# Typed graph layers on one core: one-hot tiles converted two slots ahead, and built right behind the products

## The chip, the cores and the metric

The kernel runs on 1 core of one Trainium2 chip. Its time is the device time of one execution in microseconds. TensorE is called PE below, VectorE DVE, ScalarE ACT, GpSimd POOL and SyncE SP, as in the profile.

## What is computed

A graph of 3125 nodes with 128 features and 50000 edges sorted by target passes through two typed attention layers, a mixing of their outputs, and then an attention layer and a feed-forward part. The change touches the two typed layers alone. Cut to one of them:

```
def hgt_layer(x, src, dst, ntype, etype, Wk, Wq, Wv, Wa, W_att, W_msg, pri, skip):
    k = typed_linear(x, ntype, Wk).reshape(n, H, DH)
    q = typed_linear(x, ntype, Wq).reshape(n, H, DH)
    v = typed_linear(x, ntype, Wv).reshape(n, H, DH)
    kw = edge_typed(k[src], etype, W_att)
    mv = edge_typed(v[src], etype, W_msg)
    a = (kw * q[dst]).sum(-1) * pri.T[etype] / np.sqrt(DH)
    ex = jnp.exp(a - segment_max(a, dst)[dst])
    att = ex / segment_sum(ex, dst)[dst]
    agg = segment_sum(att[:, :, None] * mv, dst)
    h_a = typed_linear(agg.reshape(n, H * DH), ntype, Wa)
    sk = jax.nn.sigmoid(skip)[ntype][:, None]
    return h_a * sk + x * (1.0 - sk)
```

## The kernel before

Nodes lie in 25 blocks of 128, edges in tiles of 128, four tiles to a quad, 98 quads. Since edges are sorted by target, a tile meets only a few blocks; each pair of a tile and a block is a step, and QUAD_STEPS lists them by quad. A prologue makes a table of keys and messages for each node and relation. Then `stream_layer` runs once for each typed layer. Every engine has one program of its own, written out in full, and they meet at semaphores only.

In a layer POOL gathers, quad after quad from the last to the first, the table rows of each edge into `ring`, which holds 15 quads (line 2129). It may refill a place once the sums of its old quad are made. For every quad:

- `mark` (DVE, line 2262) compares the edges' near targets with a row of node numbers and gives the one-hot tiles of the quad's steps in two bytes, `oh`, a ring of 88 tiles. Only layer 0 does this (`tables` is true there); it also stores the marks in memory, and layer 1 loads them.
- `turn` (PE, line 2142) transposes them, and `keep_turned` (ACT, line 2401) copies the result to `oht`. `expand` (PE, line 2150) multiplies it with the nodes' queries, so each edge has its target's row in `near_rows`.
- `multiply` (DVE, line 2272) takes the products with the gathered keys, and `reduce` (DVE, line 2278) their sums per head, the scores.

Beside the quads run side stages, and `make_plan` fixes their order. It numbers time in slots, four to a quad n (4n to 4n+3), and gives every stage a slot; each engine goes through the slots in order and does in each what is its part. Within a slot the stages heat, sum and weigh come first. For each of the 21 groups of targets the stages are scores (PE transposes, DVE scans, lines 2283 to 2299), ends, back (DVE's second scans, lines 2308 to 2317), raise (ACT's exponent, line 2409) and probs. Then `weigh` (DVE, line 2323) multiplies the gathered messages. A block's messages are summed in items, one quad by one block, 165 in a layer: `heat` (ACT, line 2428) copies the item's one-hot tiles from two bytes to four, into `hot`, which has three buffers (HOTS), and `sum` (PE, line 2188) multiplies them with the weighed messages. Behind a block's last item follow divide, turn_sums (ACT line 2434), update, renew, root (ACT, lines 2438 and 2439: a square root and an exponent on a small column, each with a load of its function table) and normalise. In layer 0 the tables of the next layer are made from the new block: mask (line 2444), turn_nodes, project, keep_kvq (line 2453) and relations.

The waits around the change are these. A heat waits for its marks and for the sum of three items before, and the sum waits for the heat:

```
wait(act, added, n - HOTS + 1)
s.copy(hot[:, n % HOTS, 0:t1 - t0 + 1, :], oh[:, first:first + t1 - t0 + 1, :]).then_inc(heated, 1)
...
pe.wait_ge(weighed, PART_AT[k, GROUPS_OF[k].hi // QUAD - q] + 1)
pe.wait_ge(heated, n + 1)
```

A mark waits until the tiles that lay at its place are heated, turned and stored. `check_plan` holds the order to that.

In layer 1 the buffers of `hot` and the products lie in the weights' tensor, so the profile names them layer_weights there.

Of the kernel before, what the change touches and what calls it, by code (L numbers as in the profile page):

```python
# [134 lines left out]
def place(q):  # L135

    return QUADS - 1 - q
# [28 lines left out]
def spread(ap, axis, n):  # L166

    shape = list(ap.shape)
    shape.insert(axis, n)
    return ap.unsqueeze(axis).to_broadcast(shape)  # L170


def wait(eng, sem, count):

    if not isinstance(count, int) or count > 0:
        eng.wait_ge(sem, count)
# [1343 lines left out]
def make_plan(tables):  # L1520


    at = {}

    def put(u, *stage):
        at.setdefault(u, []).append(stage)

    soften = weigh = adding = half0 = half1 = 0
    renewed = {}
    for k, grp in enumerate(GROUPS_OF):  # L1530
        u = max(4 * (place(grp.lo // QUAD) + 1) + 2, soften, adding - 4)
        for name, d in SOFTEN:
            put(u + d, name, k)
        soften = u + 7
        weigh = max(u + 7, weigh)
        weighed = {}
        for i, (q, _, _) in enumerate(grp.parts()):
            put(weigh + i, "weigh", k, i)
            weighed[q] = weigh + i
        weigh += len(grp.parts())  # L1540
        for i, (b, q, _, _) in enumerate(grp.items()):
            adding = max(adding, weighed[q] + 2)
            if ITEM_AT[k, i] == BLOCK_STARTS[b] and b + 2 < BLOCKS:
                adding = max(adding, renewed[b + 2] + 1)
            put(adding - 1, "heat", k, i)
            put(adding, "sum", k, i)
            adding += 1
            if ITEM_AT[k, i] + 1 == BLOCK_ITEMS[b]:
                half0 = max(adding, half0)
                for name, d in SUMS_HALF:  # L1550
                    put(half0 + d, name, BLOCKS - 1 - b)
                renewed[b] = half0 + dict(SUMS_HALF)["renew"]
                half0 += 9
                if tables:
                    half1 = max(half0, half1)
                    for name, d in TABLES_HALF:
                        put(half1 + d, name, BLOCKS - 1 - b)
                    half1 += 12
    return {u: sorted(stages, key=lambda stage: stage[0] not in ("heat", "sum", "weigh")) for u, stages in at.items()}
# [41 lines left out]
def check_plan(plan):  # L1601


    slot = {s: u for u, stages in plan.items() for s in stages}
    for k, i, _, q, _, _ in ITEM_LIST:
        for later in range(QUADS):
            if OH_OLD[later] is not None and q >= OH_OLD[later]:
                assert slot["heat", k, i] <= 4 * (place(later) - 2) + 2
        if q >= SLOTS:
            assert slot["sum", k, i] <= 4 * (place(q - SLOTS) + 1)  # L1610

# [450 lines left out]
def stream_layer(nc, g, w, layer, x, y, tab_in, tab_out):  # L2062


    tables = tab_out is not None
    plan = make_plan(tables)
    last_slot = max(plan)
    check_plan(plan)
    K = len(GROUPS_OF)
    with Phase(nc, f"stream{layer}") as p:  # L2070
# [51 lines left out]
        with p.block() as block:  # L2122
# [129 lines left out]
            def _(dve):  # L2252
                v, ch = nc.vector, Chain(dve, chain)

                def mark(q):
                    start, n = QUAD_STEPS[q]
                    if OH_OLD[q] is not None:
                        dve.wait_ge(heated, QUAD_ITEMS[OH_OLD[q]])
                        dve.wait_ge(flipped, place(OH_OLD[q]) + 1)
                        for old in OH_OVER[q]:  # L2260
                            dve.wait_ge(oh_sent[place(old) % 4], 16 * (place(old) // 4 + 1))
                    v.tensor_tensor(oh[:, OH_AT[q]:OH_AT[q] + n, :], spread(w.near[:, start:start + n], 2, P),
                                    spread(g.iota_bf[:], 1, n), ALU.is_equal).then_inc(marked, 1)

                def multiply(q):
                    n = len(tiles_of(q))
                    at = at_ring(q * QUAD)
                    half = place(q) % 2
                    dve.wait_ge(expanded, place(q) + 1)
                    dve.wait_ge(gathered[q % SLOTS], filled(q))  # L2270
                    wait(dve, summed, place(q) - 1)
                    v.tensor_tensor(prod[:, half, 0:n], ring[:, at:at + n, D:2 * D], near_rows[half][:, 0:n, :], ALU.mult)\  # L2272
                        .then_inc(scored, 1)

                def reduce(q):
                    n = len(tiles_of(q))
                    dve.wait_ge(scored, place(q) + 1)
                    v.tensor_reduce(score[:, q * QUAD:q * QUAD + n, :],
                                    prod[:, place(q) % 2, 0:n].rearrange("p t (h d) -> p t h d", h=HEADS0), X, ALU.add).then_inc(summed, 1)
# [81 lines left out]
                def side(u):  # L2361
                    for s in plan.get(u, ()):
                        stage(*s)
# [10 lines left out]
                for n in range(QUADS + 1):  # L2374
                    q = QUADS - 1 - n
                    side(4 * n)
                    if n:
                        multiply(q + 1)
                    side(4 * n + 1)
                    if n:  # L2380
                        reduce(q + 1)
                    side(4 * n + 2)
                    if tables and q >= 2:
                        mark(q - 2)
                    side(4 * n + 3)
                for u in range(4 * (QUADS + 1), last_slot + 1):
                    side(u)
# [1477 lines left out]
```

## Time and profile before

| | us |
|---|---|
| median of 3 runs | 2731.74 |
| lowest and highest of them | 2728.34, 2732.08 |
| the profiled execution's own time | 2732.51 |
| its span, first to last instruction | 2730.8 |
| PE busy in the span | 1820.9 (67%) |
| DVE busy | 1577.5 (58%) |
| POOL busy | 1531.6 (56%) |
| ACT busy | 762.8 (28%) |

Times in the profile count from the start of the span. The two typed layers lie between 188 and 1356 us; the prologue stands before them, and the mixing, the last attention and the feed-forward part behind. A line of waits reads: engine, tile and line that waited, what it waited for, us in total, times, the longest. In a timeline a line has its start, its length, what it is, and in brackets the idle time before it with what ended it.

### The profile page before, as it was taken

How to read it: one execution, taken by the hardware profiler on the slowest of the kernel's cores; microseconds unless marked ns; L12 is line 12 of the kernel's file. 1: busy time of each engine (PE TensorE's matmuls, PEld its weight loads, DVE VectorE, ACT ScalarE, POOL GpSimd, SP SyncE). 2: the span in 40 equal slices, each digit the busy share in tenths (PEclk: the TensorE clock that was granted, in tenths of full speed). 3: DMA queues.
4: the chain of work that ended last, by engine and by line, in shares of the span. 5: the costliest groups of instructions: out<-in, count | busy, mean ns of one | idle time of the engine just before them, and what ended most of it. 6: DMA issues, size and time to landing. Idle time of an engine off the chain costs nothing. (4 is left out here: it accounts for less than half of the span.)

```text
span 2730.8 us, 42461 instructions
## 1 busy us (share of the span) xinstructions
PE 1820.9 (67%) x14821; PEld 1468.1 (54%) x14822; DVE 1577.5 (58%) x4150; ACT 762.8 (28%) x1803; POOL 1531.6 (56%) x1569
## 2 busy tenths in 40 slices
PE   5977888888875777775477565565556554431598
PEld 4756777677664767665411355454444333221597
DVE  6646777766764778765571677777753222221564
ACT  3434666555431454332254000000000000000122
POOL 0017766566646777777300477777757777777000
PEclk9987999989876888877699666656556655555799
DMA  4335655555525665655275488777733333221453
GB/s 162 151 145 180 198 188 186 167 170 176 174 89 180 186 192 174 182 166 158 93 251 162 116 208 221 189 204 197 182 90 113 98 93 90 87 81 63 158 186 109
DMA packets 252494, 424.34 MB, mean 155 GB/s; under 512 B 42588, under 2 KB 178762, under 8 KB 248682
## 3 DMA queue, kind: packets, MB, share of 16 engines
q1 hardware_dynamic: 185530, 243.19, 28.6%
q0 software_dynamic: 62560, 154.65, 20.4%
q10 hardware_dynamic: 4176, 23.62, 2.2%
q8 instruction: 125, 2.05, 0.3%
q14 instruction: 103, 0.84, 0.1%
HBM read 285.92 MB, written 135.37 MB: 154 GB/s over the span
## 5 line engine op out<-in xcount | busy, mean ns | idle before, releaser
L2129 POOL DMA_INDIRECT stream_ring<-rel_tab,rel_idx x391 | 404.7, 1035 | 381.5 <-issue 303.3
L2650 POOL DMA_INDIRECT attend_ring<-q_tab,src_idx x391 | 371.2, 949 | 323.1 <-POOLq L279 204.2
L2129 POOL DMA_INDIRECT stream_ring<-next_tab,rel_idx x391 | 379.3, 970 | 161.0 <-issue 115.1
L2661 POOL DMA_INDIRECT messages<-attend_ring,pos x391 | 376.3, 962 | 134.8 <-issue 125.6
L2150 PE MATMUL stream_near_rows<-q_parts,stream_oht 128*128 128x128 bf16 x3294 | 322.8, 243 | 45.8 <-DVE layer_weights L2272 25.0
L2150 PEld LDWEIGHTS stream_near_rows<-q_parts,stream_oht 128*128 128x128 bf16 x3294 | 261.1, 111 | 85.1 <-issue 61.2
L2708 PE MATMUL attend_vals<-v_parts_w,attend_oht 128*128 128x128 bf16 x1647 | 178.3, 298 | 164.0 <-DVE attend_ring L2850 163.9
L2850 DVE TENSOR_TENSOR attend_ring<-attend_vals,probs_w 128x512 f32<-128x512 f32 (+1 forms) x98 | 67.6, 690 | 354.9 <-DMA messages<-attend_ring,pos 334.6
L2708 PEld LDWEIGHTS attend_vals<-v_parts_w,attend_oht 128*128 128x128 bf16 x1647 | 158.4, 139 | 209.7 <-issue 209.0
L2708 PE MATMUL attend_near_rows<-q_parts_window,attend_oht 128*128 128x128 bf16 x1647 | 196.6, 287 | 39.6 <-DVE layer_weights L2811 36.8
L2188 PE MATMUL stream_sums<-stream_ring,layer_weights 128*128 128x132 f32 x1152 | 195.2, 318 | 34.6 <-DVE stream_ring L2323 18.8
L2188 PE MATMUL stream_sums<-stream_ring,stream_hot 128*128 128x132 f32 x1152 | 183.5, 304 | 27.3 <-ACT stream_hot L2428 22.2
L2188 PEld LDWEIGHTS stream_sums<-stream_ring,layer_weights 128*128 128x128 f32 x1152 | 169.2, 221 | 40.8 <-DVE stream_ring L2323 17.9
L2323 DVE TENSOR_TENSOR stream_ring<-stream_ring 128x512 f32<-128x512 f32 (+3 forms) x286 | 176.5, 641 | 16.1 <-ACT stream_ring L2417 16.1
L2188 PEld LDWEIGHTS stream_sums<-stream_ring,stream_hot 128*128 128x128 f32 x1152 | 158.2, 209 | 34.0 <-issue 20.6
L2708 PEld LDWEIGHTS attend_near_rows<-q_parts_window,attend_oht 128*128 128x128 bf16 x1647 | 147.4, 129 | 50.3 <-issue 35.3
L3128 PE MATMUL finish_sums<-finish_hot,finish_msgs 128*128 128x128 f32 x850 | 108.2, 278 | 57.3 <-DVE finish_hot L3061 57.3
L2986 ACT COPY attend_ring<-src 128x4 f32<-128x4 f32 (+1 forms) x98 | 18.8, 197 | 450.9 <-DMA messages<-attend_ring,pos 450.6
L2967 ACT ACTIVATE layer_weights<-layer_weights 128x128 f32<-128x128 f32 (+10 forms) x42 | 13.0, 310 | 436.1 <-DVE layer_weights L2880 436.0
L3128 PEld LDWEIGHTS finish_sums<-finish_hot,finish_msgs 128*128 128x128 f32 x850 | 103.6, 196 | 57.6 <-DVE finish_hot L3061 57.6
L2272 DVE TENSOR_TENSOR layer_weights<-stream_ring,stream_near_rows 128x512 f32<-128x512 f32 (+1 forms) x98 | 67.0, 684 | 116.7 <-DMA stream_ring<-next_tab,rel_idx 65.0
L2401 ACT COPY stream_oht<-stream_turned_oh 128x512 bf16<-128x512 bf16 (+5 forms) x98 | 73.9, 754 | 169.3 <-PE stream_turned_oh L2142 169.1
(327 smaller groups left out, 3655.3 us busy)
## 6 DMA issues: line engine op xcount, KB each, us to landing
messages<-zeros SPq DMA_DIRECT2D x85, 330.0 KB
finish_msgs<-messages SPq DMA_DIRECT2D x25, 1122.0 KB
edges_late_edges<-edge_attr SPq DMA_DIRECT2D x49, 512.0 KB
rel_tab<-prologue_tab SPq DMA_DIRECT2D x25, 768.0 KB, 3.2
next_tab<-layer_weights ACTq DMA_DIRECT2D x25, 768.0 KB
attend_oht<-by_node_marks SPq DMA_DIRECT2D x40, 256.0 KB
attend_oht<-by_node_marks SPq DMA_DIRECT2D x76, 128.0 KB
stream_ring<-rel_tab,rel_idx POOLq DMA_INDIRECT x391, 3.3
```

Source lines behind the costliest of these rows:

```text
L2129: nc.gpsimd.indirect_dma_start(out=ring[:, at_ring(t), 0:2 * D], out_offset=None, in_=tab_in, in_offset=bass.IndirectOffsetOnAxis(ap=g.rel ...
L2150: mm = t_.matmul(near_rows[place(q) % 2][:, at, :], oht[:, place(q) % sheets, k * P:(k + 1) * P], g.q_parts[:, b, a, :], start=(b == block ...
L2188: mm = t_.matmul(sums[c % 2][:, 0:D + HEADS0], hot[:, n % HOTS, t - t0, :], ring[:, at_ring(t), D:ROW], start=(first and t == t0), stop=(f ...
L2272: v.tensor_tensor(prod[:, half, 0:n], ring[:, at:at + n, D:2 * D], near_rows[half][:, 0:n, :], ALU.mult)\
L2323: v.tensor_tensor(rows(1), rows(0), spread(ring[:, at, 2 * D:ROW], 3, D // HEADS0), ALU.mult).then_inc(weighed, 1)
L2401: s.copy(oht[:, place(q) % 2, 0:n * P], turned_oh[:, 0:n * P]).then_inc(copied, 1)
L2650: nc.gpsimd.indirect_dma_start(out=ring[:, at_ring(t), :], out_offset=None, in_=g.q_tab, in_offset=bass.IndirectOffsetOnAxis(ap=g.src_idx[ ...
L2661: nc.gpsimd.indirect_dma_start(out=g.messages, out_offset=bass.IndirectOffsetOnAxis(ap=g.pos[:, t:t + 1], axis=0), in_=sent[:, slot, t % Q ...
L2708: mm = t_.matmul(rows[:, at, :], oht[:, seq % SHEETS, k * P:(k + 1) * P], parts[:, b, a, :], start=(b == blocks[0] and a == 0), stop=(b == ...
L2850: v.tensor_tensor(sent[:, slot, 0:n, 0:D].rearrange("p t (h d) -> p t h d", h=HEADS1), vals[m % 2][:, 0:n, :].rearrange("p t (h d) -> p t ...
L2986: s.copy(sent[:, slot, 0:n, D], g.src[:, q * QUAD:q * QUAD + n]).then_inc(named, 1)
L3128: mm = t_.matmul(sums[h][:, 0:P], msgs[:, n % LOADED_BLOCKS, t, 0:D], hot[:, h, t, :], start=(t == 0), stop=(t == SRC_TILES - 1))
```

## The change

The plan puts each heat two slots ahead of its sum instead of one. That holds for both typed layers. In layer 0 DVE makes the marks of the quad after the next directly behind the products of a quad, before the first side slot and the reduction; before, they stood behind the third side slot's work. The check of the plan is tightened by a slot.

```diff
--- before.py
+++ after.py
@@ -1542,7 +1542,7 @@
             adding = max(adding, weighed[q] + 2)
             if ITEM_AT[k, i] == BLOCK_STARTS[b] and b + 2 < BLOCKS:
                 adding = max(adding, renewed[b + 2] + 1)
-            put(adding - 1, "heat", k, i)
+            put(adding - 2, "heat", k, i)
             put(adding, "sum", k, i)
             adding += 1
             if ITEM_AT[k, i] + 1 == BLOCK_ITEMS[b]:
@@ -1605,7 +1605,7 @@
     for k, i, _, q, _, _ in ITEM_LIST:
         for later in range(QUADS):
             if OH_OLD[later] is not None and q >= OH_OLD[later]:
-                assert slot["heat", k, i] <= 4 * (place(later) - 2) + 2
+                assert slot["heat", k, i] <= 4 * (place(later) - 2) + 1
         if q >= SLOTS:
             assert slot["sum", k, i] <= 4 * (place(q - SLOTS) + 1)
 
@@ -2376,12 +2376,12 @@
                     side(4 * n)
                     if n:
                         multiply(q + 1)
+                    if tables and q >= 2:
+                        mark(q - 2)
                     side(4 * n + 1)
                     if n:
                         reduce(q + 1)
                     side(4 * n + 2)
-                    if tables and q >= 2:
-                        mark(q - 2)
                     side(4 * n + 3)
                 for u in range(4 * (QUADS + 1), last_slot + 1):
                     side(u)
```

On ACT, layer 0, around one root. The names are those of the tiles: stream_hot the marks in four bytes (heat), stream_oht the turned marks, stream_node_b what keep_kvq copies, stream_std the root. Before:

```order
L2434 COPY stream_aggt<-stream_sums 128x128
L2428 CAST stream_hot<-stream_oh 128x128
L2401 COPY stream_oht<-stream_turned_oh 128x640
L2428 CAST stream_hot<-stream_oh 128x512
L2438 ACT_TABLE_LOAD
L2438 ACTIVATE stream_std<-stream_mv,stream_eps 128x1
L2439 ACT_TABLE_LOAD
L2439 ACTIVATE stream_warm<-stream_warm 128x1
L2428 CAST stream_hot<-stream_oh 128x512 x2
L2428 CAST stream_hot<-stream_oh 128x128
L2444 ACTIVATE layer_weights<-xb,mask 128x128 x3
```

And now:

```order
L2434 COPY stream_aggt<-stream_sums 128x128
L2428 CAST stream_hot<-stream_oh 128x128
L2428 CAST stream_hot<-stream_oh 128x512
L2401 COPY stream_oht<-stream_turned_oh 128x640
L2428 CAST stream_hot<-stream_oh 128x512
L2438 ACT_TABLE_LOAD
L2438 ACTIVATE stream_std<-stream_mv,stream_eps 128x1
L2439 ACT_TABLE_LOAD
L2439 ACTIVATE stream_warm<-stream_warm 128x1
L2428 CAST stream_hot<-stream_oh 128x512
L2428 CAST stream_hot<-stream_oh 128x128
L2444 ACTIVATE layer_weights<-xb,mask 128x128 x3
```

One heat moved from behind the copy of the turned marks to ahead of it, and one from behind the root's loads to ahead of them.

On DVE, layer 0, around a group's second scans (lines 2308 to 2317). stream_oh are the marks in two bytes, stream_prod the products, rec the scores. Before:

```order
L2285 SCALAR_TENSOR_TENSOR stream_bw<-win_mask,stream_carry,stream_soft 100x128
L2312 TENSOR_TENSOR stream_fw<-stream_fw,stream_bw 100x128
L2317 TENSOR_TENSOR stream_fw<-stream_soft,stream_fw 100x128
L2262 TENSOR_TENSOR stream_oh<-win_near,iota_bf 128x896
L2272 TENSOR_TENSOR stream_prod<-stream_ring,stream_near_rows 128x512
L2278 TENSOR_REDUCE rec<-stream_prod 128x16
L2323 TENSOR_TENSOR stream_ring<-stream_ring 128x2x128
L2262 TENSOR_TENSOR stream_oh<-win_near,iota_bf 128x1024
```

And now:

```order
L2285 SCALAR_TENSOR_TENSOR stream_bw<-win_mask,stream_carry,stream_soft 100x128
L2312 TENSOR_TENSOR stream_fw<-stream_fw,stream_bw 100x128
L2317 TENSOR_TENSOR stream_fw<-stream_soft,stream_fw 100x128
L2272 TENSOR_TENSOR stream_prod<-stream_ring,stream_near_rows 128x512
L2262 TENSOR_TENSOR stream_oh<-win_near,iota_bf 128x1024
L2278 TENSOR_REDUCE rec<-stream_prod 128x16
L2323 TENSOR_TENSOR stream_ring<-stream_ring 128x2x128
L2323 TENSOR_TENSOR stream_ring<-stream_ring 128x4x128
```

The marks of 128x896 that stood behind the scans are no longer here: they were made behind the products before. Those of 128x1024 now stand ahead of the reduction and the weighing. The orders of PE, POOL and SP are the same as before.

## Rows read from the trace of the kernel before

**Rows 1.** Windows: length, busy PE, PEld, DVE, ACT, POOL (count), PE clock, DMA share, GB/s.
```profile
225.00:786.00 561.00, 469.52 (x4121) 401.00 (x4121) 412.90 (x993) 316.81 (x651) 377.21 (x366) 0.91 0.57 180
826.00:1326.00 500.00, 349.43 (x3056) 313.22 (x3056) 330.75 (x842) 176.64 (x347) 378.35 (x390) 0.78 0.58 175
```

**Rows 2.** Gathers of both layers: ns least/median/most, first and last start.
```profile
L2129 POOL DMA_INDIRECT stream_ring<-rel_tab,rel_idx x391: 941/946/3137, 190.8 to 785.8; - x196
L2129 POOL DMA_INDIRECT stream_ring<-next_tab,rel_idx x391: 942/946/2000, 828.9 to 1326.1; - x196
```

**Rows 3.** Waits of POOL, 225 to 786: us in total, times, longest.
```profile
POOL stream_ring L2129 <- PE stream_sums L2188: 78.2, 19, 14.3
```

**Rows 4.** Waits of PE, 225 to 786.
```profile
PE stream_sums L2188 <- ACT stream_hot L2428: 22.2, 23, 2.4
PE stream_turned_oh L2142 <- DVE stream_oh L2262: 20.3, 20, 2.5
PE stream_soft L2178 <- ACT stream_expo L2409: 12.8, 6, 4.6
PE stream_node_a L2216 <- ACT layer_weights L2453: 8.9, 11, 3.8
PE stream_node_a L2203 <- ACT layer_weights L2444: 4.8, 5, 1.3
PE stream_sums L2196 <- ACT stream_aggt L2434: 4.5, 9, 0.8
PE stream_soft L2168 <- DVE stream_picks L2299: 3.5, 4, 1.0
...
PE stream_soft L2163 <- DVE rec L2278: 1.9, 3, 1.1
```

**Rows 5.** Groups by line, whole span: busy us and mean ns.
```profile
L2428 ACT CAST stream_hot<-stream_oh 128x512 f32<-128x512 bf16 (+3 forms) x165 | 88.7, 569 | 8.9 <-PE stream_sums L2188 4.2 <-ACT layer_weights L2464 4.1 <-DVE stream_oh L2262 0.5
L2262 DVE TENSOR_TENSOR stream_oh<-win_near,iota_bf 128x512 bf16<-128x512 bf16 (+5 forms) x98 | 87.8, 897 | 0.1
```

**Rows 6.** Timeline of PE and ACT, 281 to 285, around one root.
```profile
280.79 1.28 ACT L2438 ACT_TABLE_LOAD   x1
...
282.08 0.29 ACT L2438 ACTIVATE stream_std<-stream_mv,stream_eps 128x1 f32<-128x1 f32 x1
...
282.39 1.28 ACT L2439 ACT_TABLE_LOAD   x1
...
283.80 1.32 ACT L2428 CAST stream_hot<-stream_oh 128x512 f32<-128x512 bf16 x3
...
284.54 1.14 PE L2188 MATMUL stream_sums<-stream_ring,stream_hot 128*128 128x132 f32 x8 [2.05 <-ACT stream_hot L2428]
```

**Rows 7.** The same at the last of the eight long waits, near 697.
```profile
697.32 1.66 PE L2188 MATMUL stream_sums<-stream_ring,stream_hot 128*128 128x132 f32 x6 [2.22 <-ACT stream_hot L2428]
```

**Rows 8.** Timeline around a late set of marks, 319 to 322.
```profile
320.36 1.08 DVE L2262 TENSOR_TENSOR stream_oh<-win_near,iota_bf 128x896 bf16<-128x896 bf16 x1
320.48 0.31 ACT L2409 ACTIVATE stream_expo<-stream_fw 100x128 f32<-100x128 f32 x1 [0.26 <-DVE stream_fw L2317]
...
321.50 0.56 PE L2142 MATMUL stream_turned_oh<-ident_bf,stream_oh 128*128 128x128 bf16 x7 [1.59 <-DVE stream_oh L2262]
```

**Rows 9.** Waits of DVE, 225 to 786.
```profile
DVE stream_fw L2283 <- PE stream_soft L2163: 21.4, 16, 3.2
```

**Rows 10.** Waits of PE, 188 to 225.
```profile
PE stream_turned_oh L2142 <- DVE stream_oh L2262: 15.7, 6, 12.0
```

**Rows 11.** Second layer, 826 to 1326: waits of POOL.
```profile
POOL stream_ring L2129 <- issue: 114.8, 377, 0.3
...
POOL stream_ring L2129 <- PE stream_sums L2188: 3.7, 12, 0.3
```

**Rows 12.** Second layer, 826 to 1326: waits of DVE.
```profile
DVE layer_weights L2272 <- DMA stream_ring<-next_tab,rel_idx: 65.0, 32, 7.3
```

**Rows 13.** Second layer, 826 to 1326: waits of ACT.
```profile
ACT layer_weights L2428 <- PE stream_sums L2188: 66.8, 62, 3.5
```
## The prediction, before the changed kernel had run

> **What bounds the kernel now.** The change touches the two typed layers only. Their gathers start from 190.8 to 785.8 us of the profile and from 828.9 to 1326.1 [rows 2]. I looked first at what holds the gathers on POOL, since they feed everything. In the middle of layer 0, from 225 to 786, POOL stands 78.2 us for the sums that free its ring [rows 3]. So gathers are not the bound there; the consumers are. The windows show them: PE is busy 469.5 of 561 us (84%), DVE 412.9 (74%), ACT 316.8 (56%) [rows 1]. None is full; PE, the fullest, idles 91.5 us in short waits for DVE and ACT. The largest are the two that the change addresses: 22.2 us in 23 waits for marks in four bytes, and 20.3 us in 20 waits of the turning transposes for marks in two bytes [rows 4]. In layer 1 it is otherwise. POOL is busy 378.4 us and spends 114.8 us between its instructions, together 493 of the 500 us, and waits 3.7 us for sums [rows 1, 11]. There the gathers are the bound: DVE waits 65.0 us for their data [rows 12]. What is saved on PE in layer 1 is hidden behind them.
>
> The unit of what follows is the slot. The 98 quads make 392 slots, and the gathers of layer 0 take 785.8 - 190.8 = 595 us [rows 2], 1.52 us each. In a quad n the slots are 4n to 4n+3.
>
> **Part 1, heats a slot earlier (both layers).** No instruction is added. ACT makes 165 heats of 0.57 us in each layer [rows 5], now two slots (3.0 us) ahead of their sum instead of one. Eight of the 23 waits are long, 1.60 to 2.40 us, 15.8 us together; each stands behind a root. The first shows how: ACT begins the root at 280.79 and can heat again at 283.80, so it is away for 3.01 us, twice a slot, and PE waits 2.05 us for the first heat behind it [rows 6]; the last is the same [rows 7]. With the next heat made ahead of the root, PE has one sum more to work on and each long wait shrinks by a slot. What is left of the eight is 3.6 us (each less 1.52, none below 0). The other fifteen, 6.4 us together, none over 1.2 us, go. Gross gain: 22.2 - 3.6 = 18.6 us.
>
> Against it: what stands behind the moved heat on ACT comes 0.57 us later wherever ACT was late already. PE meets a late ACT 25 times: 11 for projected rows (8.9 us), 5 for masked rows (4.8), 9 for the copied sums (4.5) [rows 4]. The least is nothing, the most 25 x 0.57 = 14.3 us. I take half of them, 12 x 0.57 = 6.8 us, because at several of these places the same number of heats still stands ahead. Net 11.8 us, between 4.3 and 18.6.
>
> The heat also has a wait of its own: its buffer must have been read by the sum of three items ago. 90 of the 162 items that have such a forerunner find its sum exactly three slots before their own. A heat there used to have two slots of distance from it and now has one. ACT in slot u then cannot pass PE's slot u-1, and root, exponent and copies queue behind it. Where ACT runs ahead this wait is large already: 66.8 us in layer 1 [rows 13]. In layer 0 it is 4.2 us over the whole layer [rows 5], and what ACT does in slot u mostly needs PE's slot u-1 or u anyway. I take nothing for it; as an upper bound it eats all of the gross gain (a rival below).
>
> On the root, the Trainium skill (ScalarE: Activation LUTs, section What ACT_TABLE_LOAD costs) says that a switch costs about 1283 ns for the load and 1380 ns of drain, 2.66 us together. The load's 1.28 us agrees; no drain shows, the activation starts at 282.08, right behind the load that began at 280.79 [rows 6]. With the page's figure a root would last some 5.8 us, a slot could not cover it, the eight long waits would stay, and the forecast would be near 2723 us. The measurement decides.
>
> **Part 2, marks right behind the products (layer 0).** One operation of 0.90 us on average [rows 5], 98 times, moves on DVE ahead of the first side slot, the reduction and the second side slot. PE needs it at the turn of the next quad, so it gains two slots, 3.0 us. The longest wait from 225 on is 2.5 us [rows 4], so all 20 go: gross 20.3 us. The 15.7 us before 225, 12.0 of them at once [rows 10], I leave out: there PE stands behind gathers that still fill the ring.
>
> Against it: the reduction and the stages of slots 4n+1 and 4n+2 come 0.90 us later. The first transpose and scans of 17 of the layer's 21 groups and the second scans of 20 stand in such slots, 37 places. One such place shows [rows 8]: the marks start at 320.36, behind the second scans, and PE waits 1.59 us for them, while ACT takes the scans' result at 320.48. With the marks first, the turn is early and the exponent may be late. I charge 0.90 for each of the 6 waits for an exponent (5.4 us) and half of that for each of the 4 + 3 waits for picks and scores (3.1 us) [rows 4]. The least is nothing, since DVE stands 21.4 us in 16 waits for the scores' transpose [rows 9], which is cover for marks; the most is 37 x 0.90 = 33.3 us. If that cover is gone, the charge rises towards it. Net 11.8 us, between -13.0 and 20.3.
>
> The marks' own conditions (the old marks heated, turned and stored) have cost DVE 0.1 us so far [rows 5]. The tightest three of 67 quads now wait for a heat of slot 4n+1; two slots earlier on DVE and one on ACT leaves them a margin near what it was. PE, POOL and SP keep their order. SP's store of the marks can leave earlier; nobody waits for it. I take nothing for these.
>
> **Sum.** 11.8 + 11.8 = 23.6 us. Not all reaches the end: PE comes sooner to things that DVE and ACT have not ready. Between half and all of it I take four fifths, as DVE idles a quarter of the stretch and can follow: 19 us. The ring's 78.2 us [rows 3] is no limit for that. The worst ends give +9, the best -39. The profiled execution took 2732.5 us, 0.8 above the median of the three runs (2731.74); from the median, 2731.7 - 19 = 2713 us. Layer 1 and all behind it I cost at nothing; their cover is the gathers, and if these were not the bound, layer 1 has 4.3 us to give or its 62 waits of ACT to lengthen.
>
> **Rivals.**
> (a) Only the marks help. The ring of three hot buffers holds ACT back and returns what the earlier heat gives. For: the 90 tight items and the waits of layer 1 [rows 13]. Against: only 4.2 us in layer 0. Time: 2731.7 - 0.8 x 11.8 = 2722. Nearly the same comes out if the eight long waits stay behind their roots, 12.2 us less gain: 0.8 x (23.6 - 12.2) = 9, 2723; the root's 3.01 us speak against it [rows 6].
> (b) No change. The engines are coupled both ways; each wait taken from PE comes back at the next thing that it needs. For: three engines with no bound among them, six other kinds of waits of PE [rows 4]. Against: two big waits with room behind them. Time: 2732.
> (c) Slower. The marks hold up the scans. The chain from scan over exponent to weights and sums is long, and 0.90 us in each of 37 places costs 33.3 us, against 20.3 for the marks; with the heats' net at its low end of 4.3 the sum is 33.3 - 20.3 - 4.3 = 9 us more, 2741. It decides once PE meets the whole delay in more than 33 of the 37 places, (4.3 + 20.3 + 5.5) / 0.90. Against: at 16 scans DVE waits for PE, not PE for DVE [rows 9].
> (d) More than forecast, through PE's clock. The granted clock is 0.91 on average [rows 1], so with the two levels of 1.2 and 2.4 GHz about 18% of the stretch, 100 us, are at the lower. If with fewer idle gaps a quarter of that went to the upper level, 25 us x 84% busy would be halved: 11 us more, 2702. Nothing here shows that these gaps are what lowers it. The Trainium skill (TensorE: Matmul & The Clock Gate, section What's actually happening) says that the default state is throttled and activity releases it; by that rule this case would be the likelier.
> That the change does not do what it says is excluded for the order: both moves stand in it.
>
> **Numbers.** A measurement of this kernel tells about 0.2% from no change, 5.5 us. Forecast 0.55 (own range 2700 to 2724), (a) 0.13, (b) 0.14, (c) 0.09, (d) 0.09. Faster: 0.55 and 0.09, and 0.10 of (a), is 0.74. Same: (b) and the rest of (a), 0.17. Slower 0.09. The range reaches from below (d) to just above (b), 2694 to 2735; it leaves out (c) and the best end of the sum.
>
> **What would show it.** PE's waits for marks in four bytes in layer 0 fall from 22.2 to about 4 us, those of the turns after 225 from 20.3 to nearly 0; waits for exponents rise by some 5 and those for projected, masked and copied rows by some 7; POOL's wait for sums shrinks by about 19 us, and layer 0's last gather starts near 767 instead of 786; layer 1 keeps its length within 2 us. It is wrong if POOL's 78.2 us stay, if heats wait much more than 4 us for sums in layer 0, or if the scans' and exponents' waits grow by more than the turns' shrink.

## The result and the profile after

| | before, beside it | the change |
|---|---|---|
| median of four runs | 2731.91 us | 2698.47 us |
| lowest to highest | 2728.34 to 2735.38 | 2694.13 to 2704.84 |
| span of the profiled execution | 2730.8 | 2692.4 |
| mean granted clock over the span | 0.756 | 0.762 |

The ratio is 0.988, with a 95% interval of 0.9861 to 0.9899: some 33 us faster. The forecast was 2713, a gain of 19. The direction was right and the time lies within the whole range (2694 to 2735), but below the forecast's own 2700 to 2724, nearest to rival (d); almost half of the gain was not foreseen. The two profiled executions lie 38.4 us apart in span, a little more than the medians, since the change's is the fastest of its four.

First, where in the program it lies. These are the gathers of both layers, to be held against [rows 2].

```profile
L2129 POOL DMA_INDIRECT stream_ring<-rel_tab,rel_idx x391: 942/946/2092, 191.7 to 754.3; - x196
L2129 POOL DMA_INDIRECT stream_ring<-next_tab,rel_idx x391: 942/946/1487, 796.3 to 1290.1; - x196
```

The gathers of layer 0 took 595.0 us from first to last start and now take 562.6: 32.4 less. Those of layer 1 took 497.2 and take 493.8: 3.4 less. Most of the 38.4 is in layer 0, as forecast; layer 1 gave a little more than the 2 us allowed to it.

Then, which part of a layer. The windows from 225 us to the last gather, and the same stretch of layer 1, against [rows 1] (columns as there: length, busy PE, PEld, DVE, ACT, POOL with counts, PE clock, DMA share, GB/s).

```profile
225.00:754.00 529.00, 450.17 (x4132) 389.19 (x4131) 412.79 (x999) 316.94 (x652) 374.51 (x365) 0.95 0.60 190
795.00:1292.00 497.00, 348.73 (x3057) 312.29 (x3057) 332.30 (x845) 177.61 (x350) 375.89 (x391) 0.78 0.59 177
```

This is the row from which the result is read. The stretch is 32 us shorter, and it splits in two. PE's idle time fell from 561.0 - 469.5 = 91.5 us to 529.0 - 450.2 = 78.8: 12.7 less. PE's busy time fell from 469.5 to 450.2: 19.3 less, though it ran the same products (4132 against 4121; some records can be missing). The products themselves became shorter, and the last column but two points to the reason: the granted clock rose from 0.91 to 0.95. The experiments test that. DVE and ACT are busy for as long as before.

What PE waits for now, against [rows 4] (us in total, times, longest).

```profile
PE stream_soft L2178 <- ACT stream_expo L2409: 16.9, 10, 5.2
PE stream_node_a L2216 <- ACT layer_weights L2453: 9.3, 9, 3.5
PE stream_sums L2188 <- ACT stream_hot L2428: 7.8, 9, 1.9
PE stream_sums L2188 <- DVE stream_ring L2323: 5.8, 9, 1.3
PE stream_soft L2163 <- DVE rec L2278: 5.8, 6, 1.7
PE stream_node_a L2203 <- ACT layer_weights L2444: 5.7, 6, 1.7
PE stream_sums L2188 <- issue: 4.7, 5, 1.3
PE stream_sums L2196 <- ACT stream_aggt L2434: 4.3, 10, 0.8
PE stream_soft L2168 <- DVE stream_picks L2299: 3.5, 5, 0.9
...
PE stream_sums L2193 <- DVE stream_agg L2329: 3.0, 2, 1.9
...
PE stream_turned_oh L2142 <- DVE stream_oh L2262: 0.2, 1, 0.2
```

The two waits that the change addresses went from 22.2 + 20.3 us to 7.8 + 0.2: 34.5 us gone. PE's idle time as a whole fell by 12.7 only. The rest came back in smaller waits for things that PE now reaches sooner or that DVE makes later: exponents (+4.1), weighed messages (from 0.4 to 5.8), scores (+3.9), sums of a block divided (3.0, none before), and 4.7 us ahead of sums for which the profile names no releaser (none before).

At the first root the earlier heat does what the prediction said of it. This is the timeline of PE and ACT there (start, duration, engine, line; a wait would stand in brackets), against [rows 6].

```profile
278.95 0.62 ACT L2428 CAST stream_hot<-stream_oh 128x512 f32<-128x512 bf16 x1
...
279.59 1.28 ACT L2438 ACT_TABLE_LOAD   x1
...
280.82 1.12 PE L2188 MATMUL stream_sums<-stream_ring,stream_hot 128*128 128x132 f32 x8
...
281.20 1.28 ACT L2439 ACT_TABLE_LOAD   x1
...
282.60 0.60 ACT L2428 CAST stream_hot<-stream_oh 128x512 f32<-128x512 bf16 x1
```

ACT makes one more heat at 278.95, ahead of the root. It is away from 279.59 to 282.60, 3.01 us as before, but PE has the sum of 280.82 to work on and doesn't wait; before, it stood 2.05 us behind the same root.

Last, the ring: POOL's wait for sums from 225 to the last gather, 29.1 us less than before [rows 3].

```profile
POOL stream_ring L2129 <- PE stream_sums L2188: 49.1, 18, 13.0
```

### The profile page after: what moved, and what is told of

Read it like the earlier page. It is cut to its first block and busy times, and to the rows that moved or that the text cites. A ratio compares the mean times of both kernels' runs of the same rounds, so it can differ in the third digit from the quotient of the medians.

```text
span 2692.4 us, 42461 instructions
## 1 busy us (share of the span) xinstructions
PE 1804.3 (67%) x14821; PEld 1459.6 (54%) x14822; DVE 1577.1 (59%) x4150; ACT 763.0 (28%) x1803; POOL 1523.6 (57%) x1569
## 3 DMA queue, kind: packets, MB, share of 16 engines
q8 instruction: 125, 2.05, 0.3%
## 5 line engine op out<-in xcount | busy, mean ns | idle before, releaser
L2188 PE MATMUL stream_sums<-stream_ring,stream_hot 128*128 128x132 f32 x1152 | 176.9, 297 | 23.8 <-DVE stream_ring L2323 9.3
L2323 DVE TENSOR_TENSOR stream_ring<-stream_ring 128x512 f32<-128x512 f32 (+3 forms) x286 | 175.7, 644 | 12.1 <-ACT stream_ring L2417 12.1
L2188 PEld LDWEIGHTS stream_sums<-stream_ring,stream_hot 128*128 128x128 f32 x1152 | 152.2, 202 | 28.9 <-issue 13.9
L1690 PE MATMUL edges_late_sums<-edges_late_edges,wc 128*8 128x512 f32 x196 | 93.7, 599 | 38.3 <-DMA edges_late_edges<-edge_attr 22.3
```

Source lines behind the costliest of these rows:

```text
L1690: self.nc.tensor.matmul(self.sums[i % 2][0:HEADS1, :], self.g.wc[:], self.edges[:, i // 2 % EDGE_SLOTS, at], start=True, stop=True)\
L2188: mm = t_.matmul(sums[c % 2][:, 0:D + HEADS0], hot[:, n % HOTS, t - t0, :], ring[:, at_ring(t), D:ROW], start=(first and t == t0), stop=(f ...
L2323: v.tensor_tensor(rows(1), rows(0), spread(ring[:, at, 2 * D:ROW], 3, D // HEADS0), ALU.mult).then_inc(weighed, 1)
```

## The experiments

Two questions were open. Which of the two moves brought what, and is PE's clock a cause or a by-product? Each kernel was timed four to six times, with the kernel before beside it. Gains are (1 - ratio) x 2731 us. An interval is worth 3.4 to 4.1 us on each side, and 5.2 for the change; so two gains differ clearly only from some 5 to 6 us on. All but the filled kernels run exactly the instructions of before; the filled ones add products whose results nobody reads, and one clearing of a tile of zeros.

| kernel | median, us (lowest to highest) | before, beside it | ratio (95%) | gain |
|---|---|---|---|---|
| the change | 2698.47 (2694.13–2704.84) | 2731.91 | 0.988 (0.9861–0.9899) | 32.8 |
| heats only | 2710.76 (2706.81–2713.37) | 2730.45 | 0.993 (0.9918–0.9943) | 19.1 |
| marks only | 2716.39 (2713.51–2720.09) | 2730.45 | 0.9953 (0.9941–0.9966) | 12.8 |
| before, filled | 2705.3 (2702.37–2709.55) | 2730.45 | 0.9914 (0.99–0.9927) | 23.5 |
| before, filled behind the waits | 2749.03 (2747.33–2750.29) | 2729.8 | 1.0072 (1.0058–1.0086) | -19.7 |
| the change, filled | 2689.95 (2687.18–2694.2) | 2728.88 | 0.9854 (0.9841–0.9867) | 39.9 |
| heats only, filled | 2694.01 (2691.23–2695.41) | 2729.8 | 0.9872 (0.9857–0.9887) | 35.0 |
| marks only, filled | 2708.25 (2704.2–2711.4) | 2729.8 | 0.9919 (0.9905–0.9932) | 22.1 |
| the change, 14 slots | 2703.29 (2698.93–2707.64) | 2728.88 | 0.9904 (0.9891–0.9917) | 26.2 |
| the same, four hot buffers | 2702.43 (2700.04–2703.56) | 2728.88 | 0.9902 (0.9888–0.9916) | 26.8 |
| marks behind the reduction | 2707.34 (2701.92–2713.31) | 2728.88 | 0.9921 (0.9908–0.9934) | 21.6 |

**One part at a time.** Before, with the heats moved alone:

```
-            put(adding - 1, "heat", k, i)
+            put(adding - 2, "heat", k, i)
```

> The heats alone two slots ahead, the marks where they were. My theory (each part works on its own waits, and PE's clock gives back about as much again): PE's waits for marks in four bytes between 225 us and the last gather of layer 0 fall from 22.2 to 5 to 8 us, the turns' waits stay near 20 us, the time falls by 14 to 20 us, to about 2715 us. Rival (the ring of three buffers holds ACT back, so that only the marks help): 2728 us or more. Rival (the heats alone are the whole gain): 2700 us.

And before, with the marks moved alone:

```
                         multiply(q + 1)
+                    if tables and q >= 2:
+                        mark(q - 2)
                     side(4 * n + 1)
...
                     side(4 * n + 2)
-                    if tables and q >= 2:
-                        mark(q - 2)
```

> The marks alone right behind the products, heats one slot ahead. My theory: the turns' waits between 225 us and the last gather fall from 20.3 us to under 2, waits for exponents and scores grow by 5 to 8 us, those for marks in four bytes stay near 22 us, the time falls by 12 to 20 us, to about 2716 us. Rival (the marks hold up the scans as much as they help the turns): 2728 us or more. If the two parts share one gain, this run and the one with the heats alone fall by more than 33 us together; if they are independent, by 30 to 36.

The gains are 19.1 and 12.8, together 31.9 against 32.8 of both. Within the intervals the parts add up, and both lie where they were expected. But they are made of different things. With the heats alone, the window from 225 to the last gather (765.9) reads:

```profile
225.00:766.00 541.00, 457.39 (x4131) 392.67 (x4131) 415.62 (x999) 317.17 (x651) 378.72 (x366) 0.93 0.59 186
```

Idle is 83.6 us, 7.9 below before; busy 12.1 below. The wait for heats is down to 8.7 us (5 to 8 expected), that of the turns stays at 19.8. With the marks alone (last gather 773.2):

```profile
225.00:773.00 548.00, 453.18 (x4131) 389.72 (x4131) 412.74 (x998) 315.02 (x651) 377.90 (x365) 0.95 0.58 184
```

Here idle is 548.0 - 453.2 = 94.8 us, 3.3 **more** than before, and all of the gain is in busy time, 16.3 us less at a clock of 0.95. PE's waits of this kernel show where the turns' 20.3 us went:

```profile
PE stream_sums L2188 <- ACT stream_hot L2428: 21.4, 21, 2.5
PE stream_soft L2178 <- ACT stream_expo L2409: 16.9, 10, 5.2
PE stream_sums L2188 <- DVE stream_ring L2323: 9.7, 12, 1.4
...
PE stream_soft L2163 <- DVE rec L2278: 5.3, 6, 1.6
...
PE stream_sums L2193 <- DVE stream_agg L2329: 3.0, 2, 1.9
...
PE stream_turned_oh L2142 <- DVE stream_oh L2262: 0.2, 1, 0.2
```

The turns' wait is gone, and exponents (+4.1), weighed messages (+9.3), scores (+3.4) and divided sums (+3.0) return 19.8 us; smaller ones return the rest, 3.2 us of it without a named releaser. As idle time, this part is worth nothing.

**Is the clock a cause?** In the kernel before, one long wait shows what a gap can do. These are windows of 2 us around a wait of 4.63 us for an exponent (columns as in the windows above):

```profile
535.00:537.00 2.00, 0.00 (x0) 0.00 (x0) 1.86 (x6) 1.28 (x1) 0.00 (x0) 1.00 0.73 305
...
539.00:541.00 2.00, 1.77 (x21) 1.77 (x22) 0.72 (x4) 2.00 (x7) 0.00 (x0) 0.70 0.30 115
541.00:543.00 2.00, 2.00 (x15) 1.86 (x14) 2.00 (x4) 1.30 (x4) 0.00 (x0) 0.50 0.30 115
543.00:545.00 2.00, 2.00 (x20) 2.00 (x18) 2.00 (x5) 0.39 (x1) 1.40 (x2) 0.95 0.19 66
```

and PE's timeline of the same microseconds:

```profile
539.23 0.30 PE L2178 MATMUL stream_soft<-ident,stream_expo 92*128 92x92 f32 x1 [4.63 <-ACT stream_expo L2409]
...
541.63 0.84 PE L2150 MATMUL stream_near_rows<-q_parts,stream_oht 128*128 128x128 bf16 x6
...
546.36 0.50 PE L2150 MATMUL stream_near_rows<-q_parts,stream_oht 128*128 128x128 bf16 x6
```

During the gap the row still says 1.00; when work is back the clock falls to 0.70 and to 0.50, which is the 1.2 GHz level, while PE is busy nearly all of the time, and only then returns. Six products of one form take 0.84 us at 541.63 and 0.50 at 546.36. So a gap can be paid twice: as idle time, and as slower products behind it. The Trainium skill (TensorE: Matmul & The Clock Gate, section What's actually happening) says that the throttled state is the default and activity releases it; here the trace agrees in that the clock fell after an idle stretch and came back with PE at work.

Not every gap is paid twice, and the fall does not always wait for the work. In the kernel before, the clock stays at 1.00 in and behind the wait of 2.05 us that ends at 284.54:

```profile
283.00:284.00 1.00, 0.00 (x0) 0.00 (x0) 1.00 (x3) 0.99 (x3) 0.77 (x1) 1.00 0.65 207
...
285.00:286.00 1.00, 1.00 (x13) 0.99 (x12) 0.72 (x4) 0.90 (x4) 0.70 (x2) 1.00 0.66 246
```

And in the changed kernel it falls inside a wait of 2.93 us, from 752.53 to 755.46:

```profile
751.00:753.00 2.00, 1.49 (x17) 1.08 (x17) 1.05 (x4) 0.00 (x0) 1.49 (x2) 0.96 0.47 131
753.00:755.00 2.00, 0.00 (x0) 0.00 (x0) 1.84 (x7) 0.00 (x0) 1.60 (x2) 0.50 0.36 98
```

To see whether this is what the change gained, I put products that nobody needs into the gaps of the kernel before, ahead of 38 of the 40 waits of PE of 0.8 us or more in layer 0 between 225 and 786: 871 products of 128 columns, each wait with about as many as it lasted. They are put by a table of places, ahead of a stage, of a sum's heat or of a turn; the order of what was there stays.

```
+                def fill(n, j, count):
+                    for _ in range(count):
+                        t_.matmul(near_rows[n % 2][:, j + 1, :], g.ident_bf[:], g.ident_bf[:], start=True, stop=True)
...
                         pe.wait_ge(weighed, PART_AT[k, GROUPS_OF[k].hi // QUAD - q] + 1)
+                        for _ in range(FILLS_OF_SUMS.get(n, 0) if tables else 0):
+                            t_.matmul(sums[c % 2][:, 0:D], g.ident_bf[:], nil[:], start=first, stop=first)
                         pe.wait_ge(heated, n + 1)
...
+                        if tables and u // 4 < QUADS:
+                            fill(u // 4, u % 4, FILLS.get((*s, 0)[:3], 0))
                         stage(*s)
```

> The kernel before, with small matrix products of no use (128 columns in two bytes, onto parts of PSUM that nobody reads or a sum that they leave as it is) put ahead of 38 of the 40 waits of PE in layer 0 that were 0.8 us or longer in the profile of before; they would take 47 us of the 66 us of those waits at the upper clock. No real work is taken away or made earlier. My theory (the gaps pull PE's clock down, and the clock is about half of the change's gain): the granted clock between 225 us and the last gather rises from 0.91 to 0.95 or more and the time falls by 5 to 20 us although PE does more. Rival (the clock does not depend on these gaps): the clock stays at 0.91, and the time is the same or up to 15 us more, since some of the products run past their wait.

More work made the kernel faster by 23.5 us, more than the 5 to 20 expected. Its window (last gather 765.5), and the group of the added products (busy us, mean ns):

```profile
225.00:765.00 540.00, 487.48 (x5002) 422.81 (x5002) 413.52 (x995) 315.47 (x650) 377.42 (x365) 0.99 0.59 187
```

```profile
L2162 PE MATMUL stream_near_rows<-ident_bf 128*128 128x128 bf16 x734 | 46.4, 219 | 0.0
L2196 PE MATMUL stream_sums<-stream_nil,ident_bf 128*128 128x128 bf16 x137 | 8.5, 219 | 0.1
```

The clock is 0.99. Of 487.5 us busy the added products hold 54.9, so the kernel's own hold 432.6, against 469.5 before: 36.9 us less for the same work. Idle and added products together, 52.5 + 54.9 = 107.4, are 15.9 more than the idle time before; 36.9 - 15.9 = 21.0 is the 21 us by which the stretch is shorter.

It could be that any added work does this, wherever it stands. So the same 871 products, each group now right **behind** the instruction that waits (the groups of the sums and of the turns are moved in the same way):

```
                 def side(u):
                     for s in plan.get(u, ()):
-                        if tables and u // 4 < QUADS:
-                            fill(u // 4, u % 4, FILLS.get((*s, 0)[:3], 0))
                         stage(*s)
+                        if tables and u // 4 < QUADS:
+                            fill(u // 4, u % 4, FILLS.get((*s, 0)[:3], 0))
```

> The kernel before with the same products of no use as in the first filled run, but each group right behind the instruction that waited instead of ahead of it: PE does the same work, the waits stay open. Theory (what pays is that the open stretch of PE is closed while it waits anyway): PE loses up to the 47 us of added work, partly hidden in other waits, and the time is 2735 to 2770 us, with a clock of 0.91 to 0.96. Rival (any added work of PE raises the clock enough, wherever it stands): the clock is 0.98 or more and the time below 2725.

It is 19.7 us slower than before, as expected, and 43 us from its twin. The window (last gather 805.1), the groups of the added products and the longest waits:

```profile
225.00:805.00 580.00, 497.82 (x4982) 435.42 (x4982) 411.84 (x992) 316.34 (x649) 373.27 (x365) 0.96 0.55 174
```

```profile
L2162 PE MATMUL stream_near_rows<-ident_bf 128*128 128x128 bf16 x727 | 53.4, 237 | 0.0
L2197 PE MATMUL stream_sums<-stream_nil,ident_bf 128*128 128x128 bf16 x137 | 9.9, 237 | 9.1 <-ACT stream_hot L2447 7.2 <-DVE stream_ring L2340 1.9
```

```profile
PE stream_turned_oh L2147 <- DVE stream_oh L2279: 16.3, 16, 2.4
PE stream_sums L2199 <- ACT stream_hot L2447: 13.1, 20, 2.4
PE stream_soft L2187 <- ACT stream_expo L2428: 12.2, 6, 4.6
```

Idle is 82.2 us: the gaps stay and the products come on top, 63.3 us of them. The kernel's own products take 434.5 us, hardly more than with the gaps filled (432.6). So the clock gain does not need closed gaps: with them open and work added behind, the granted clock is 0.96 and the kernel's own products are as short. But there the added work costs its full time. It pays only where PE would have stood.

**What is the change worth when the clock is held?** The same fill, with places read anew from each kernel's own waits: the change (38 of its 41 waits of 0.8 us or more), the heats alone (38) and the marks alone (43).

> The changed kernel with small products of no use ahead of 38 of its own 41 waits of PE in layer 0 of 0.8 us or more (40 us of them at the upper clock). In the kernel before the same filling gave 25 us, with the granted clock from 0.91 to 0.99. Theory (the change's gain is in part the same clock gain, since it closed gaps): the clock rises from 0.95 to 0.99, and only the rest of the clock gain is to be had, 8 to 16 us: 2683 to 2691 us, clearly less than 25 below 2698. Rival (filling and the change are independent, the filling gives its 25 us again): 2674 us. Rival (filling gives nothing where the long gaps are gone): 2698 us.

> The heats' part alone, with small products of no use ahead of 38 waits of its own profile, so that the clock is near its upper level as in the two filled runs before. Filled, the kernel before took 2705.3 us and the changed one 2690.0, so the whole change is worth 15 us without the clock. Theory from PE's idle time (the heats' part took 7.9 us of idle time away, the marks' part none): this run takes 2693 to 2698 us, two thirds of the 15 us or more. Rival (the two parts are worth the same, as their unfilled 20 and 14 us suggest): 2698 to 2702. The granted clock is 0.98 to 0.99.

> The marks' part alone, filled in the same way (43 of its waits). Theory (the marks' part gains by the clock alone: its idle time between 225 us and the last gather was 94.8 us against 91.5 before): 2702 to 2706 us, about the 2705.3 of the filled kernel before. Rival (the forecast's term, 11.8 us of waits less, four fifths kept): 2694 to 2698 us. The granted clock is 0.98 to 0.99.

Their windows, in this order (last gathers 748.7, 750.4 and 766.0):

```profile
225.00:748.00 523.00, 476.80 (x4886) 417.43 (x4885) 411.22 (x995) 315.22 (x648) 375.60 (x364) 0.99 0.60 192
```

```profile
225.00:750.00 525.00, 476.62 (x4901) 414.36 (x4899) 412.16 (x993) 314.65 (x647) 377.55 (x362) 0.99 0.60 191
```

```profile
225.00:766.00 541.00, 486.05 (x5042) 424.20 (x5040) 411.05 (x996) 314.04 (x648) 380.47 (x365) 0.99 0.59 186
```

All stand at 0.99. Against the filled kernel before (gain 23.5), the change is worth 39.9 - 23.5 = 16.4 us, the heats 11.5, the marks -1.4, which is nothing within the intervals. On top of the heats the marks come to 39.9 - 35.0 = 4.9, which the intervals (3.6 and 4.1) don't tell from nothing either. So about half of the change's 32.8 us is order and the other half clock, which agrees in the main with the windows (12.7 idle, 19.3 busy). One part of the busy time isn't clock: in the filled change the added products hold 49.4 us, so its own hold 427.4, 5.2 less than in the filled kernel before (432.6) at the same 0.99; the traces don't say why. The change and the heats filled came out where they were expected; the marks filled missed 2702 to 2706 by 2 us on the slow side. The change with its gaps filled has the lowest median of all, 2689.95 us, 1.46% below before; its interval and that of the change itself just overlap.

**The ring of hot buffers.** Rival (a) held that three buffers take back what the earlier heat gives. In the change ACT does wait there: 16.2 us in 25 waits between 225 and 754. The change with four buffers and 15 quads gave no time, as it doesn't fit: a tensor that needs 512 bytes in each partition of SBUF finds 20. So both kernels here have 14 quads.

```
-SLOTS = 15
+SLOTS = 14
...
-HOTS = 3
+HOTS = 4
```

> The changed kernel with a gather ring of 14 quads instead of 15, as the base for the next run, which needs the room. POOL waits 49.1 us for ring places in layer 0 of the changed kernel and is ahead of the consumers there, so one place less moves these waits and costs little: 2697 to 2704 us. If the ring's depth matters, 2705 or more.

> The changed kernel with 14 quads in the ring and four buffers for the marks in four bytes instead of three. To be read against the run with 14 quads alone. ACT's 16.2 us in 25 waits for sums in layer 0 go to 2 us or less. If they hold up what stands behind them on ACT, as rival (a) of the prediction has it, the time falls by 3 to 10 us against that run. If they are idle time of ACT, as I took them, it is the same within 2 us.

ACT's wait with three buffers, and then with four (225 to the last gather):

```profile
ACT stream_hot L2428 <- PE stream_sums L2188: 17.9, 27, 2.0
```

```profile
ACT stream_hot L2428 <- PE stream_sums L2188: 1.4, 5, 0.5
```

The wait goes from 17.9 to 1.4 us, and the time stays, 2703.29 and 2702.43, as do PE's waits for heats, 7.3 us in both. ACT has room to wait; three buffers are no limit, as expected of waits that nobody stands behind. That is shown for 14 quads alone. The quad less costs 6.6 us by the ratios, but the two intervals overlap.

**Marks one step later.** Do the marks cost something by standing ahead of the reduction, on which the scores hang? The change, with the marks between the reduction and slot 4n+2:

```
                         multiply(q + 1)
-                    if tables and q >= 2:
-                        mark(q - 2)
                     side(4 * n + 1)
                     if n:
                         reduce(q + 1)
+                    if tables and q >= 2:
+                        mark(q - 2)
                     side(4 * n + 2)
```

> The changed kernel with the marks behind the reduction instead of ahead of it: still ahead of the third side slot, so the turns have about one slot less. In the changed kernel the waits for scores are 5.8 us (1.9 before) and those for exponents 16.9 (12.8 before), since the marks stand ahead of them. If the place ahead of the reduction costs what I charged (8.5 us before the cut to four fifths) and the turns need only one slot more than before, the waits for scores fall back to 2 us, the turns' waits stay under 4 us, and the time is 2 to 6 us below 2698. Rival (the two slots are needed): the turns' waits come back to 6 to 12 us and the time is 2 to 8 us above 2698. Equal within 2 us if the two cancel.

PE's waits there (225 to 763), of which the scores' wait in the change is 5.8:

```profile
PE stream_soft L2178 <- ACT stream_expo L2409: 17.4, 8, 5.6
...
PE stream_turned_oh L2142 <- DVE stream_oh L2262: 4.4, 8, 1.1
...
PE stream_soft L2163 <- DVE rec L2278: 1.7, 2, 1.1
```

The scores' wait shrinks by 4.1 and the turns' grows by 4.2, an even trade. Still it is 11 us slower than the change by the ratios, worse than the rival's 2 to 8 and with less of the turns' wait than the rival had (4.4 against 6 to 12). Its window shows idle 538.0 - 456.6 = 81.4, 2.6 more than the change, and PE busy 456.6, 6.4 more, at a clock of 0.93. Counted in steps of 2 us from 225 on, 38 of its stretches have a clock under 0.75; the change has 27, before 44, marks alone 29, heats alone 40. Nearly the same sum of waits, laid otherwise, gives another clock.

## Why the prediction was right and wrong

- **What bounds the kernel.** Right. Layer 0 gave 32.4 of the 38.4 us between the profiled executions, layer 1 3.4, and POOL's wait for sums shrank with it, 78.2 to 49.1, by 29 where 19 was forecast. The last gather was forecast near 767 and starts at 754.3, 13 us earlier: the clock gave some 19 us that were not in the forecast, the idle time 6 less than it.
- **Part 1, heats (11.8 us before the four fifths, 9.4 after).** Right in kind and near in size. PE's wait for heats fell to 7.8 us (forecast 4), idle time by 7.9 with this part alone, and with the clock held the part is worth 11.5. The charge of 6.8 us on what stands behind the moved heat was close in sum but spread otherwise. With this part alone 13.5 us of waits for heats went and idle time fell by 7.9, so 5.6 came back; but projected, masked and copied rows together grew only from 18.2 to 20.2. What the prediction left out is the 12.1 us of shorter products that came with it.
- **The heat's own wait, taken at nothing.** ACT now waits 16.2 us for sums in layer 0 where 4.2 stood before. "Heats wait much more than 4 us for sums" was one of the signs of being wrong; it came, and by the kernels of 14 quads it costs nothing.
- **Part 2, marks (11.8 us, 9.4 after).** This term failed, though the part's gain of 12.8 looks like it. The gross 20.3 us did go, to 0.2. The charge of 8.5 was too small: 19.8 us came back, and the largest item, 9.3 us of weighed messages, was not in it at all. DVE's multiplication of the gathered messages stands in the side slots behind the marks just as the scans do; I had followed only the scans. (Whether the marks delay it by themselves or through the later exponents, on which it hangs, no run separates.) The measured idle term was not 11.8 us less but 3.3 more, and the 12.8 are clock. That the gain came out near the term is luck. The recorded test, whether the scans' and exponents' waits grow by more than the turns' shrink, did not catch it: exponents grew by 4.1 and scores by 3.4 against 20.1. It would have had to count every wait.
- **The marks' conditions, taken at nothing.** Two of the three tight quads do cost DVE something: it now waits 1.59 and 3.35 us there for a heat (at 387.75 and 427.29), where the conditions had cost 0.1 in all. PE stands behind DVE at neither place.
- **The root.** Right at the first one. ACT is away 3.01 us, and the earlier heat bridges it. The drain that the Trainium skill adds (ScalarE: Activation LUTs, section What ACT_TABLE_LOAD costs), with which the eight long waits would have stayed, does not show here.
- **Four fifths of the sum.** It multiplied a quantity that was near for one part and wrong for the other, 23.6 x 0.8 = 19 against 12.7 of idle time and 16.4 with the clock held. The headline missed by the clock, some 19 us put at nothing, less the 6 us of idle time that it forecast too much.
- **Rival (a)**, the ring of three buffers: that the buffers take back the gain is refuted by the two kernels of 14 quads, that only the marks help by the 19.1 us of the heats alone. **Rival (b)**, each wait comes back elsewhere: true of the marks' idle time, not of the heats'. **Rival (c)**, marks hold up the scans: its mechanism is there (exponents +4.1, scores +3.4), far from its 33.3 us.
- **Rival (d)**, PE's clock: this is what the forecast missed. It came on top of the heats' part, and in the stead of the marks'. The working took a quarter of the 100 us at the lower level as the share that would rise, and 0.09 as its chance. By the rows, (1 - 0.91) x 2 x 561 = 101 us stood at the lower level before and (1 - 0.95) x 2 x 529 = 53 after: a half rose. At 84% busy that halves 40 us of work, 20 us, and the rows show 19.3. The way of reckoning was right, the share and the chance were not. Its counter-argument, that nothing showed the gaps to lower the clock, was an omission: the windows around the wait of 4.63 us that ends at 539.23 were in the trace of before.

What stays open is how to tell ahead which moves raise the clock. The change has as many waits of 0.8 us or more as before, 41 against 40, yet 27 slow stretches against 44; the marks alone have more idle time and fewer slow stretches. The long waits don't tell it either: of 1.6 us or more there are 18 before, 19 with the marks alone (29 slow stretches) and 10 with the heats alone (40). That more work of PE raises the clock, and raises it most in the gaps, is shown by the filled kernels, 0.99 in them and 0.96 behind them; why this arrangement of gaps lowers it less is not. Also, the fills were placed by one profile of each kernel, at full waits only, so their 7 us on top of the change is what this placing gave and no bound.

## What to carry to other kernels

Where PE is the fullest engine but not full, split the length of a stretch into PE's busy and idle time, before and after, at the same count of products: if busy time moves, look whether the granted clock moved too (here most of it went with the clock), since a forecast made of waits alone then has the wrong size. Price waits by what they cost as idle time and by how much slower the products around them run; one wait may cost no clock and the next much. When an operation is moved ahead on an in-order engine, list everything that stands behind it up to its old place, weighting and copies as well as the chain that looks longest. And where a wait of PE is known and can't be removed, a few products that nobody reads, issued ahead of it, can pay; behind it they only cost.

## What the runs showed of the hardware

- Added work can shorten a kernel: 871 more products ahead of waits made it 23.5 us faster, behind them 19.7 us slower.
- The granted clock can fall after a gap: 1.00 in the idle window from 535 to 537, then 0.70 and 0.50 with PE busy, and 0.95 from 543. Six products of 128 columns took 0.84 us there and 0.50 later. It can fall inside one (0.50 from 753 to 755 in the change, PE idle), and it can stay (1.00 around 2.05 us of waiting before 284.54).
- From 0.91 to 0.99 of granted clock the kernel's own products in this stretch went from 469.5 to 432.6 us, 8% of the busy time of a kernel whose mean clock was at 0.91 already.
- The load of a function table took 1.28 us and the activation followed 0.01 us behind it (from 279.59 to 280.88), in the change as before.
